# First batch's queries of the local attention moved into the recurrence's tail, second batch's turned X loaded at the stage's start

## The chip, the cores and the metric

The kernel runs on one core of a Trainium2 chip. The metric is the device time of one execution in microseconds (us), the median of the runs shown. One more execution was taken by the hardware profiler; all rows below come from that one.

## What is computed

A two-layer transformer on X of 8 batches x 512 tokens x 256 features, float32. Layer 0 is a gated recurrence with local attention, then an attention over the batch positions with a mixture of experts; layer 1 is a retention layer and a SwiGLU. Only the first part matters here:

```python
G = sigmoid(einsum(Xp, w_G) + b_G)            # 8 heads, E = 4 rows of gates
K, V = einsum(Xp, w_K), einsum(Xp, w_V)
A = 1 - minimum(G.sum(heads), 1)
nK, nV = scan(A, G*K, init_K), scan(A, G*V, init_V)   # the recurrence, over time with stride L = 32
uk, uv = windows of L = 32 of recK, recV for each token
Q = einsum(Xp, w_Q)                           # the queries: 8 heads x 64
probs = softmax(Q . uk / sqrt(64))            # over E*L = 128 keys
Y = (probs . uv) @ w_O
```

## The kernel before, in words

`build` runs stages one after the other, each in a `Block` of its own, with a barrier of all engines between two blocks. The two stages here are `recurrence` and `window_attention`.

**recurrence** goes over 32 tiles of 128 tokens in a software pipeline written by hand (`stream`): in step t PE makes keys and values of tile t (`keys_values`, L463), turns X of tile t+1, transposes the sums of tile t-3 (`sums_turned`, L485), makes the sums of tile t-2 (`sums`, L474) and turns the decays of tile t. ScalarE (ACT) evacuates: `summed` (L543, sums_of) and `decays` (L556, AT); it also issues half of the DMAs that deal K and V out by groups of 16 tokens (`deal`, L551; SP issues the others, L370). GpSimd (POOL) spreads the gates (`spread`, L417) once a dealt tile has landed, and opens the scan; VectorE (DVE) scans (L631). Three peeled steps, t = NT = 32, 33 and 34, drain the pipeline: in them only the sums of tiles 30 and 31 and the transposes and scans of 29 to 31 are left. In steps 32 and 33 PE also does `warm(8)` (L500): eight products of the identity into psKV[1], which nobody reads, between `sums_turned` and `sums`. The stage's last instruction is the scan of tile 31. During the stage SP loads the window attention's weights and, at 71 us, the turned X of batch 0 into XS.

**window_attention** goes over 8 batches x 8 pairs of blocks of 32 tokens (p = 0 to 63). A batch needs 13 makes: the queries of 8 heads (`make` "Q", L743: XS times wq, evacuated with scale 1/8 into QT by ACT, L840) and 5 groups of turned values ("V", L747: transposes of Rec, evacuated by ACT, L844). The makes of batch 0 all stand ahead of the loop, in four PSUM banks in turn (`opening`); those of batch t+1 are spread over the eight steps of batch t by the tables `early` and `late`. In a step PE runs in this order: `scores(p)` (L762 the mask, L768 the products), an early make, `transposes(p-1)` (L780), a projection, `values(p-2)` (L793, L799), a late make. Step 0 has no early make and the late make of batch 1's first queries; step 1 has the early make of its second head. `scores(p)` waits for all four exponentials of step p-1, since psS is one buffer; `scores(0)` also waits for two casts by POOL (L722, L723), behind `clear_finished`, which clears the semaphores of the stage before. ACT's order in a step is: YT, the early make's evacuation, four exponentials (L854), the late make's evacuation.

SP loads XS for batch t once all 13 makes of batch t-1 are issued, for batch 1 too:

```python
for t in range(1, NB):
    sp.wait_ge(b_ready, t * MADE)
    sp.dma_start(XS[:, :, :], k.xT_dram[:, :, t * T:(t + 1) * T]).then_inc(x_ready, 16)
```

Of the kernel before, what the change touches and what calls it, by code (L numbers as in the profile page):

```python
# [25 lines left out]
P = 128  # L26
# [155 lines left out]
class WindowWeights:  # L182


    def __init__(self, k, ctx):
        self.wq = k.sb(ctx, "wq", [P, KC, H0 * DK])
        self.wo = k.sb(ctx, "wo", [P, 4, D])
        self.hidden = k.sb(ctx, "w_hidden", [P, 2, 2, QUERIES * E0])
        self.query = k.sb(ctx, "w_query", [P, P])
        self.K2 = k.sb(ctx, "K2", [P, 2, WIN, E0])  # L190
        self.XS = k.sb(ctx, "XS", [P, KC, T])
        self.loaded = k.sem(ctx, "w_weights")
        self.x_ready = k.sem(ctx, "w_x_ready")
        self.k_copied = [k.sem(ctx, f"w_k_copied{r}") for r in range(2)]
        self.a = k.a
        self.k = k
# [81 lines left out]
def recurrence(k, w, following):  # L278
# [10 lines left out]
    with ExitStack() as ctx:  # L289
# [19 lines left out]
        psS = k.ps(ctx, "psSums", [P, NG // 2, P])  # L309
        s_ready, s_evac = k.sem(ctx, "r_s_ready"), k.sem(ctx, "r_s_evac")  # L310
        xn_ready, t_ready, t_evac = k.sem(ctx, "r_xn_ready"), k.sem(ctx, "r_t_ready"), k.sem(ctx, "r_t_evac")
        g_added, g_exp, g_gate = k.sem(ctx, "r_g_added"), k.sem(ctx, "r_g_exp"), k.sem(ctx, "r_g_gate")
# [130 lines left out]
        def _(pe):  # L443
# [4 lines left out]
            def turned(c):  # L448
                pe.wait_ge(xn_ready, c.t + 1)
                pe.wait_ge(t_evac, c.t)  # L450
                for h in range(KC):
                    mm = pe.transpose(psT[:, h, :], XN[:, c.x, h * P:(h + 1) * P], k.ident[:, :])
                mm.then_inc(t_ready, 1)
# [41 lines left out]

            def warm(times):

                pe.wait_ge(kv_evac, NT * NP + NP)
                for _ in range(times):
                    pe.matmul(psKV[1][:, 0:P], k.ident[:, :], k.ident[:, :], start=True, stop=True)  # L500

            def step(i, s, has):
                if has(0):
                    keys_values(Tile(i, s, 0))
                if has(1):
                    turned(Tile(i, s, 1))
                if has(-3):
                    sums_turned(Tile(i, s, -3))
                if isinstance(i, int) and NT <= i * TS + s < NT + 2:
                    warm(8)  # L510
                if has(-2):
                    sums(Tile(i, s, -2))
                if has(0):
                    decays_turned(Tile(i, s, 0))
# [4 lines left out]
        def _(act):  # L519
# [20 lines left out]
            def summed(c):  # L540
                act.wait_ge(s_ready, c.t + 1 + 2)
                act.wait_ge(c_ready, c.t)
                nc.scalar.copy(sums_of[:, :, :], psS[:, :, :]).then_inc(s_evac, 1)  # L543

            def deal(c):

                act.wait_ge(kv_evac, c.t * NP + NP + NP)
                act.wait_ge(g_gate, c.t + 1 + 1)
                act.wait_ge(s_ready, c.t + 1)
                for g in range(NG // 2, NG):  # L550
                    act.dma_start(KD[:, c.x, g, :], KV[g * GT:(g + 1) * GT, c.x, :, :]).then_inc(dealt[c.x], 16)  # L551
# [6 lines left out]
            def step(i, s, has):  # L558
                if has(0):
                    exponential(Tile(i, s, 0))  # L560
                    for n in range(NP):
                        kept(Tile(i, s, 0), n)
                if has(1):
                    turned(Tile(i, s, 1))
                if has(-2):
                    summed(Tile(i, s, -2))
                if has(0):
                    deal(Tile(i, s, 0))
                    decays(Tile(i, s, 0))
# [87 lines left out]
def window_attention(k, w):  # L657
# [14 lines left out]
    order = [at[w] for w in range(IN_T) for at in (early, late) if w in at]  # L672
    MADE = len(order)
    assert MADE == H0 + NV and QB == L0 == 2 * QUERIES
    scale = 1.0 / 8.0
    with ExitStack() as ctx:
        k.open_stage(ctx)
        wq, wo, K2, XS, weights, x_ready = w.wq, w.wo, w.K2, w.XS, w.loaded, w.x_ready
        QT = [k.sb(ctx, f"QT{r}", [P, NQ, H0, QUERIES]) for r in range(2)]
        V = [k.sb(ctx, f"V{r}", [P, NQ + 1, DK]) for r in range(2)]  # L680
# [28 lines left out]
        @block.sync  # L709
        def _(sp):  # L710
            for t in range(1, NB):
                sp.wait_ge(b_ready, t * MADE)
                sp.dma_start(XS[:, :, :], k.xT_dram[:, :, t * T:(t + 1) * T]).then_inc(x_ready, 16)
                if t >= 2:
                    sp.wait_ge(s_ready, (t - 1) * IN_T)
                    w.copy_keys(sp, t)
# [13 lines left out]
        def _(pe):  # L730
            pe.wait_ge(weights, 64)

            def make(t, n, bank=psB, banks=1):

                what, part = order[n]
                if t * MADE + n >= banks:
# [78 lines left out]

            for n in range(MADE):
                make(0, n, opening[n % len(opening)], len(opening))
# [16 lines left out]
        def _(act):  # L834

            def made(t, n, bank=psB):
                what, part = order[n]
                act.wait_ge(b_ready, t * MADE + n + 1)
# [26 lines left out]

            for n in range(MADE):
                made(0, n, opening[n % len(opening)])
# [1713 lines left out]
```

## Time and profile before

| | us |
|---|---|
| median of 3 runs (lowest, highest) | 1612.85 (1606.38, 1615.53) |
| the profiled execution, its own time | 1612.78 |
| its span, first to last instruction | 1610.8 |
| recurrence ends, window attention's PE starts | 207.56, 208.04 |
| window attention's first scores | 219.02 |
| PE busy, whole span | 94% |
| mean granted TensorE clock (1 is 2.4 GHz, 0.5 is 1.2 GHz) | 0.971 |

PE is TensorE's matmuls, PEld its weight loads, DVE VectorE, ACT ScalarE, POOL GpSimd, SP SyncE; ACTq and SPq are DMA issues by those engines. A float32 matmul of L743, L463, L474 or L500 shows as two instructions. The end of a matmul is modelled; starts are safer to reckon with. L12 is line 12 of the kernel before.

### The profile page before, as it was taken

The numbers are of one execution on the slowest core, as the hardware profiler recorded it, in microseconds if no ns is written. First come the engines' busy times: TensorE is split into PE (matmuls) and PEld (weight loads), VectorE is DVE, ScalarE is ACT, GpSimd is POOL, SyncE is SP. The second block draws the span as 40 slices with busy tenths as digits, with TensorE's granted clock in tenths as the row PEclk, the third lists the DMA queues.
The fourth block names the chain that finished last, engine by engine and source line by source line (L and its number), as shares of the span: only waits on it lengthen the run. The fifth ranks groups of instructions, "written<-read, shape, count | busy, mean of one in ns | idle before, by whom it ended". The sixth has DMA issues, their size and how long they took to land. (4 is left out here: it accounts for less than half of the span.)

```text
span 1610.8 us, 37062 instructions
## 1 busy us (share of the span) xinstructions
PE 1514.3 (94%) x13466; PEld 1246.1 (77%) x13466; DVE 922.5 (57%) x2286; ACT 610.4 (38%) x1838; POOL 683.6 (42%) x818
## 2 busy tenths in 40 slices
PE   7999989999999887788699999979999999999998
PEld 5777657777777466777699999967888888888887
DVE  6555435555556869965645555336555565565552
ACT  3444445555555653455311111113333333333331
POOL 3322223333333879960633334136454545454431
PEclk9999999999999998897899999989999999999999
DMA  7665501111100010124242222210000000000000
GB/s 210 156 148 115 118 14 29 29 29 29 48 10 18 1 53 21 52 84 156 78 135 66 74 71 69 60 50 24 21 30 20 29 20 29 20 29 20 24 8 14
DMA packets 91850, 89.03 MB, mean 55 GB/s; under 512 B 11760, under 2 KB 81520, under 8 KB 90960
## 3 DMA queue, kind: packets, MB, share of 16 engines
q1 hardware_dynamic: 52176, 45.30, 10.1%
q10 hardware_dynamic: 33072, 24.38, 5.2%
q0 software_dynamic: 6480, 17.70, 4.0%
q8 instruction: 79, 1.29, 0.3%
q14 instruction: 43, 0.35, 0.1%
HBM read 43.57 MB, written 22.02 MB: 41 GB/s over the span
## 5 line engine op out<-in xcount | busy, mean ns | idle before, releaser
L726 POOL TENSOR_TENSOR probs<-probs,rs 128x384 f32<-128x384 f32 x128 | 103.3, 828 | 196.0 <-DVE rs L891 195.9
L2095 PE MATMUL n_psS<-f_XT,wgu 128*128 128x128 f32 x1536 | 182.2, 275 | 0.9 <-ACT f_XT L2215 0.8
L2095 PEld LDWEIGHTS n_psS<-f_XT,wgu 128*128 128x128 f32 x1536 | 176.6, 192 | 1.7 <-ACT f_XT L2215 1.6
L1753 POOL DMA_INDIRECT XE<-token_rows,held x71 | 71.3, 1004 | 160.9 <-PE e_psX L1772 144.9
L1782 PE MATMUL e_psH<-e_XT,e_W 128*128 128x128 f32 x1136 | 133.0, 275 | 0.8 <-DVE e_W L1854 0.8
L1782 PEld LDWEIGHTS e_psH<-e_XT,e_W 128*128 128x128 f32 x1136 | 129.8, 192 | 1.1 <-DVE e_W L1854 1.0
L1792 PE MATMUL e_psY<-w_experts,e_HT 128*128 x568 | 128.4, 379 | 0.0
L1823 ACT ACTIVATE e_HT<-e_psH 128x512 f32<-128x512 f32 x71 | 42.3, 597 | 215.3 <-PE e_psH L1782 215.3
L463 PE MATMUL psKV<-wkv,XT 128*128 128x384 f32 (+1 forms) x384 | 119.1, 460 | 0.6 <-ACT XT L534 0.6
L887 DVE TENSOR_REDUCE nm<-psS 128x2 f32<-128x384 f32 x128 | 65.4, 552 | 94.4 <-PE psS L768 93.8
L1792 PEld LDWEIGHTS e_psY<-w_experts,e_HT 128*128 128x128 f32 x568 | 105.2, 190 | 12.9
L854 ACT ACTIVATE probs<-psS,nm 128x192 f32<-128x192 f32 x256 | 104.4, 424 | 24.0 <-DVE nm L887 24.0
L1854 DVE COPY e_W<-w_experts 128x1024 f32 x71 | 72.2, 1026 | 58.6 <-PE e_psH L1782 56.8
L2315 POOL TENSOR_TENSOR n_inv<-n_var,n_mhalves 128x16 f32<-128x16 f32 x32 | 95.8, 2993 | 19.9 <-DVE n_var L2437 19.8
L463 PEld LDWEIGHTS psKV<-wkv,XT 128*128 128x128 f32 x384 | 70.5, 190 | 33.4 <-ACT XT L534 1.3
L1025 POOL TENSOR_TENSOR prodS<-w_experts 128x256 f32<-128x256 f32 x112 | 86.2, 800 | 23.8 <-ACT w_experts L1198 16.6
L2374 DVE TENSOR_TENSOR n_ST<-n_psS,causal 128x512 f32<-128x512 f32 x128 | 79.4, 683 | 25.3 <-PE n_psS L2054 25.3
L2165 PE MATMUL n_psQK<-wd,f_HT 128*128 128x256 f32 x384 | 88.4, 380 | 1.8 <-DVE f_HT L2395 1.3
L1030 POOL TENSOR_TENSOR prodV<-a_PR,w_experts 128x256 f32<-128x256 f32 x112 | 75.1, 700 | 29.0 <-issue 27.1
L2165 PEld LDWEIGHTS n_psQK<-wd,f_HT 128*128 128x128 f32 x384 | 72.7, 190 | 12.0 <-DVE f_HT L2395 2.2
L2295 POOL DMA_INDIRECT YG<-expert_out,cidx x60 | 60.3, 1005 | 33.2 <-POOL cidx L2291 24.1
L897 DVE COPY PT<-psP 128x384 f32<-128x384 f32 x128 | 70.5, 551 | 4.8 <-PE psP L780 4.5
(296 smaller groups left out, 3307.3 us busy)
## 6 DMA issues: line engine op xcount, KB each, us to landing
expert_out<-YE ACTq DMA_DIRECT2D x35, 256.0 KB, 2.1
KD<-KV ACTq DMA_DIRECT2D x128, 66.0 KB, 2.6
KD<-KV SPq DMA_DIRECT2D x128, 66.0 KB, 2.5
w_experts<-in_w ACTq DMA_DIRECT2D x10, 512.0 KB, 4.1
K<-Rec SPq DMA_DIRECT2D x8, 544.0 KB, 6.2
X<-in_x SPq DMA_DIRECT2D x8, 512.0 KB, 6.6
x_turned<-XT SPq DMA_DIRECT2D x32, 128.0 KB, 2.1
XS<-x_turned SPq DMA_DIRECT2D x8, 512.0 KB, 4.7
```

Source lines behind the costliest of these rows:

```text
L463: mm = pe.matmul(psKV[n][:, 0:last - h0 * P], XT[:, c.u, h, :], wkv[:, h, h0 * P:last], start=(h == 0), stop=(h == KC - 1))
L726: nc.gpsimd.tensor_tensor(probs[:, g % 4, :, :], probs[:, g % 4, :, :], bc(rs[:, g % 4, :].unsqueeze(2), [P, 2, KEYS]), ALU.mult).then_inc ...
L854: nc.scalar.activation(probs[:, g % 4, u, :], both[:, u, i, :], ACT.Exp, bias=nm[:, u, i:i + 1], accum_out=sums[:, g % 4, u:u + 1]).then_i ...
L1025: return eng.tensor_tensor(fwd(dst), q, bc(kk, [P, NKV, QG, HD]), ALU.mult)
L1030: return eng.tensor_tensor(fwd(dst), bc(p, [P, NKV, QG, HD]), bc(v, [P, NKV, QG, HD]), ALU.mult)
L1782: mm = pe.matmul(psH[g % 2][j][:, m, :], W1[:, j, kc, m * P:(m + 1) * P], XT[:, g % 2, kc, j * P:(j + 1) * P], start=(m == 0 and kc == 0), ...
L1792: mm = pe.matmul(psY[g % 2][:, j, :], HT[:, g % 2, j, m, :], w2[:, m * D:(m + 1) * D], start=(j == 0 and m == 0), stop=(j == tiles(g)[-1] ...
L1854: nc.vector.tensor_copy(W1[:, j, :, :].rearrange("p k n -> p (k n)"), w[:, bass.ds(expert(g * 2 + j), 1), 0:KC * FE].rearrange("p a n -> p ...
L2095: mm = pe.matmul(bank[:, m * P:(m + 1) * P], wgu[:, h, f:f + P], FT[:, h, :], start=(m == 0 and h == 0), stop=(m == HALF - 1 and h == KC - ...
L2165: mm = pe.matmul(psY, HT[:, m, :], wd[:, m, :], start=(m == 0), stop=(m == M - 1))
L2315: nc.gpsimd.tensor_tensor(inv[:, :], var[:, :], mhalves[:, :], ALU.pow).then_inc(inverse_done, 1)
L2374: nc.vector.tensor_tensor(ST[:, r, :, :, :].rearrange("p c a t -> p (c a) t"), psS[r][:, :].rearrange("p (n t) -> p n t", t=P), bc(causal[ ...
```

## The change

Three things are done. `QT0`, the buffer of the even batches' queries, is allocated ahead of both stages. In the recurrence's peeled steps `warm` is replaced by the queries of batch 0, three PSUM banks in turn: heads 0 and 1 in step 32, heads 2 and 3 in step 33 (both where `warm` stood, ahead of `sums`), head 4 in step 34 ahead of `sums_turned`, heads 5, 6 and 7 behind it; ACT evacuates them ahead of `summed` of its step. The window attention then opens with the five groups of values only. And SP no longer waits ahead of batch 1's load of XS.

```diff
+        self.QT0 = k.sb(ctx, "QT0", [P, T // L0, H0, QUERIES])
...
+        q_ready, q_evac = k.sem(ctx, "r_q_ready"), k.sem(ctx, "r_q_evac")
+        queries_at = {(NT, 0): (0, 1), (NT + 1, 0): (2, 3), (NT + 2, 0): (4,), (NT + 2, 1): (5, 6, 7)}
...  recurrence, PE
-            def warm(times):
-                pe.wait_ge(kv_evac, NT * NP + NP)
-                for _ in range(times):
-                    pe.matmul(psKV[1][:, 0:P], k.ident[:, :], k.ident[:, :], start=True, stop=True)
+            def first_queries(h):
+                if h == 0:
+                    pe.wait_ge(following.loaded, 64)
+                    pe.wait_ge(following.x_ready, 16)
+                    pe.wait_ge(kv_evac, NT * NP + NP)
+                if h >= NP:
+                    pe.wait_ge(q_evac, h - NP + 1)
+                for c in range(KC):
+                    tokens = following.XS[:, c, :].rearrange("p (b u t) -> p b u t", u=2, t=QUERIES)
+                    for u in range(2):
+                        mm = pe.matmul(psKV[h % NP][u * DK:(u + 1) * DK, 0:T // 2], following.wq[:, c, h * DK:(h + 1) * DK],
+                                       tokens[:, :, u, :], start=(c == 0), stop=(c == KC - 1), skip_group_check=True)
+                mm.then_inc(q_ready, 1)
...
+                t = i * TS + s if isinstance(i, int) else 0
+                if t == NT + 2:
+                    for h in queries_at[t, 0]:
+                        first_queries(h)
                 if has(-3):
                     sums_turned(Tile(i, s, -3))
-                if isinstance(i, int) and NT <= i * TS + s < NT + 2:
-                    warm(8)
+                if NT <= t < NT + 2:
+                    for h in queries_at[t, 0]:
+                        first_queries(h)
                 if has(-2):
                     sums(Tile(i, s, -2))
+                if t == NT + 2:
+                    for h in queries_at[t, 1]:
+                        first_queries(h)
...  recurrence, ACT
+            def first_queries(h):
+                act.wait_ge(q_ready, h + 1)
+                nc.scalar.activation(following.QT0[:, :, h, :], psKV[h % NP][:, 0:T // 2].rearrange("d (b t) -> d b t", t=QUERIES),
+                                     ACT.Copy, scale=0.125).then_inc(q_evac, 1)
...
+                if NT <= t < NT + 3:
+                    for h in queries_at[t, 0]:
+                        first_queries(h)
                 if has(-2):
                     summed(Tile(i, s, -2))
+                if t == NT + 2:
+                    for h in queries_at[t, 1]:
+                        first_queries(h)
...  window_attention
+    first_order = [("Q", h) for h in range(H0)] + [("V", n) for n in range(NV)]
-        QT = [k.sb(ctx, f"QT{r}", [P, NQ, H0, QUERIES]) for r in range(2)]
+        QT = [w.QT0, k.sb(ctx, "QT1", [P, NQ, H0, QUERIES])]
...  SP
             for t in range(1, NB):
-                sp.wait_ge(b_ready, t * MADE)
+                if t >= 2:
+                    sp.wait_ge(b_ready, t * MADE)
...  PE
-            pe.wait_ge(weights, 64)
+            pe.sem_inc(b_ready, H0)
-                what, part = order[n]
+                what, part = order[n] if t else first_order[n]
-            for n in range(MADE):
+            for n in range(H0, MADE):
                 make(0, n, opening[n % len(opening)], len(opening))
...  ACT
+            act.sem_inc(b_evac, H0)
-            for n in range(MADE):
+            for n in range(H0, MADE):
                 made(0, n, opening[n % len(opening)])
```

## Rows read from the trace of the kernel before

**Rows 1.** The page's first line.

```profile
span 1610.8 us, 37062 instructions
```

**Rows 2.** Windows: stretch, length, busy us of PE, PEld, DVE, ACT, POOL; granted clock; DMA.

```profile
219.00:223.00 4.00, 1.28 (x14) 0.98 (x16) 1.35 (x4) 1.72 (x8) 0.80 (x2) 1.00 0.42 131
223.00:227.00 4.00, 4.00 (x26) 2.17 (x22) 1.02 (x2) 0.38 (x1) 0.81 (x2) 0.58 0.00 0
...
260.00:300.00 40.00, 40.00 (x521) 29.33 (x518) 22.09 (x59) 22.13 (x100) 12.90 (x16) 1.00 0.11 29
```

**Rows 3.** Timeline, recurrence's tail: start, us, engine, line, operation, count [idle before, releaser].

```profile
195.56 4.34 ACTq L551 DMA_DIRECT2D KD<-KV  x4
...
200.50 0.58 ACT L543 COPY sums_of<-psSums 128x512 f32<-128x512 f32 x1
...
201.13 0.66 PE L485 MATMUL psC<-ident,sums_of 128*128 128x128 f32 x4 [1.55 <-ACT sums_of L543]
...
201.62 1.95 PE L500 MATMUL psKV<-ident 128*128 128x128 f32 x16
...
202.03 1.06 POOL L417 TENSOR_TENSOR GB<-own,KD 128x512 f32<-128x512 f32 x1 [0.76 <-DMA KD<-KV]
...
203.50 1.09 PE L474 MATMUL psSums<-KD,GB 128*64 128x128 f32 x16
204.64 0.59 ACT L543 COPY sums_of<-psSums 128x512 f32<-128x512 f32 x1 [3.57 <-PE psSums L474]
...
205.28 0.66 PE L485 MATMUL psC<-ident,sums_of 128*128 128x128 f32 x4 [0.69 <-ACT sums_of L543]
...
206.21 1.35 DVE L631 TENSOR_TENSOR_SCAN Rec<-AT,psC 128x128 f32<-128x128 f32 x4
```

**Rows 4.** Timeline, the window attention's opening.

```profile
208.04 1.08 PE L743 MATMUL psB<-XS,wq 128*64 128x256 f32 x8 [2.10 <-PEq L289]
...
209.17 0.39 ACT L840 ACTIVATE QT<-psB 128x256 f32<-128x256 f32 x1 [3.94 <-PE psB L743]
...
209.79 1.06 PE L743 MATMUL psO<-XS,wq 128*64 128x256 f32 x8
...
210.56 0.30 POOL L723 CAST query<-w_query 128x128 bf16<-128x128 f32 x1
...
210.79 0.66 PE L747 MATMUL psO<-ident,Rec 128*128 128x128 f32 x4
...
211.37 1.08 PE L743 MATMUL psB<-XS,wq 128*64 128x256 f32 x8
```

**Rows 5.** Timeline, steps p = 0 to 2 of the window attention.

```profile
218.57 0.59 SPq L713 DMA_DIRECT2D XS<-x_turned  x1
...
219.02 0.28 PE L762 MATMUL psS<-hidden,query 64*128 64x256 bf16 x2 [0.49 <-ACT QT L840]
...
221.80 0.42 ACT L854 ACTIVATE probs<-psS,nm 128x192 f32<-128x192 f32 x1
...
222.65 1.08 PE L743 MATMUL psB<-XS,wq 128*64 128x256 f32 x8 [2.70 <-DMA XS<-x_turned]
223.67 0.39 PE L762 MATMUL psS<-hidden,query 64*128 64x256 bf16 x2
...
227.28 0.38 ACT L840 ACTIVATE QT<-psB 128x256 f32<-128x256 f32 x1 [3.12 <-PE psB L743]
...
229.33 0.28 PE L762 MATMUL psS<-hidden,query 64*128 64x256 bf16 x2 [0.28 <-ACT probs L854]
...
230.20 0.66 PE L747 MATMUL psB<-ident,Rec 128*128 128x128 f32 x4
```

**Rows 6.** Windows, columns as in rows 2: stretches before and in falls of the clock.

```profile
204.00:208.00 4.00, 1.25 (x16) 0.77 (x12) 1.55 (x5) 0.59 (x1) 0.00 (x0) 1.00 0.00 0
...
735.00:757.00 22.00, 16.10 (x74) 14.37 (x74) 11.40 (x116) 12.15 (x29) 0.67 (x2) 0.53 0.40 134
1087.00:1090.00 3.00, 1.60 (x28) 1.17 (x20) 2.78 (x8) 0.37 (x1) 2.27 (x3) 1.00 0.00 0
```

More of the change, by code:

```diff
@@ L564, in step @@
                     turned(Tile(i, s, 1))
+                t = i * TS + s if isinstance(i, int) else 0
+                if NT <= t < NT + 3:
+                    for h in queries_at[t, 0]:
+                        first_queries(h)
                 if has(-2):
                     summed(Tile(i, s, -2))
+                if t == NT + 2:
+                    for h in queries_at[t, 1]:
+                        first_queries(h)
                 if has(0):
@@ L834, in _ @@
         def _(act):
+            act.sem_inc(b_evac, H0)
             def made(t, n, bank=psB):
-                what, part = order[n]
+                what, part = order[n] if t else first_order[n]
                 act.wait_ge(b_ready, t * MADE + n + 1)
```

## The prediction

> **What bounds the kernel now.** The sum is made against the profiled execution, whose span is 1610.8 us [rows 1] and whose own time is 1612.78, so 2.0 us lie around the span; the median of the runs is 1612.85, the same for this purpose. The change touches some 35 us in the middle of that span and leaves everything behind it as it is, so I read three views in this order. First the windows of the local attention: in 260 to 300 us PE is busy for all of 40.00 us at a granted clock of 1.00 [rows 2], and the timeline shows no waits of PE from step p = 2 (229.33 us) on. From there the stage is bound by PE's order of work, so whatever time is gained at the scores of p = 2 reaches the end of the stage, and behind the barriers also the end of the kernel: the later stages start relative to the one before. That gives the yardstick: **the start of scores(2), 229.33 now** [rows 5]. Then the timeline of the recurrence's tail, which is a chain and not bound by an engine [rows 3]: the last four DMAs that ACT issues are out at 195.56 + 4.34 = 199.90, they land and POOL spreads the gates at 202.03 to 203.09, PE makes the sums at 203.50, ACT copies them at 204.64, PE transposes at 205.28, DVE scans from 206.21 to 207.56. Last the timeline of the opening and of the first steps [rows 4, 5]: PE starts at 208.04 (0.48 us behind the last scan), makes 13 groups, and the first scores start at 219.02, 10.98 us later.
>
> **The tail, with the queries in it.** Two queries start 209.79 - 208.04 = 1.75 us apart, that is 0.875 each at full clock [rows 4]; one `warm(8)` holds PE for 203.50 - 201.62 = 1.88 us [rows 3]. So heads 0 and 1, and heads 2 and 3, take 0.13 us less than what they replace: nothing. What costs is ACT. Its copies of the queries take 0.39 us each [rows 4]. Those of heads 0 and 1 stand behind the DMA issue and AT and ahead of `summed(30)`, which starts at 200.50 now: it slips by 0.6 to 0.8 us (two copies, overlapped or not). Then `sums_turned(30)` slips from 201.13 to 201.8, and the last sums, behind heads 2 and 3, from 203.50 to 204.0 or 204.1. The gates are spread by 203.09, so they don't decide; now the end of `warm` does, after the change the queries do. Copy of the sums 1.14 us later (204.64 - 203.50), at 205.2; the copies of heads 2 and 3 fit ahead of it. Head 4 lies on PE in the time of that copy, 205.0 to 205.9; the last transposes start at 205.9 instead of 205.28 and the last scan ends at 208.2 instead of 207.56. This is no longer what ends the stage: heads 5, 6 and 7 start behind the transposes at 205.9 + 0.49 (201.62 - 201.13), head 7 at 206.4 + 1.75 = 208.1, its copy 1.13 us later (209.17 - 208.04) at 209.2, ended at 209.6. **The barrier opens 2.0 us later than now**, and PE starts the next stage at 210.1. Bounds: 1.6, if ACT's two copies overlap fully and PE is never held, to 2.8, if each of heads 4 to 7 has 0.2 us of a semaphore's delay. The nearest row for all of it is the opening itself, where the same matmuls and copies run, so I take the middle.
>
> **The opening.** Eight of 13 makes go. Five groups of values are left; one takes 0.58 us where it stands between queries (210.79 to 211.37) [rows 4], so the last one starts by 210.1 + 4 x 0.58 = 212.4, is through PE about 0.4 later and copied by 213.1. Beside it POOL: its last cast ends at 210.56 + 0.30 = 210.86 [rows 4], 2.82 us behind PE's start, hidden now under the queries and **exposed after**: 210.1 + 2.8, plus 0.1 to 0.2 for two more semaphores to clear and until PE sees it: 213.1. Both ends meet; if the values were free, the casts would still hold the scores. So scores(0) start 3.0 us behind PE's start instead of 10.98, a gain of 8.0, less 2.0 for the barrier: at 213.1, **5.9 us earlier**.
>
> **The load of XS.** SP issues it as the block opens, at 210.1; now 222.65 - 218.57 = 4.1 us pass from issue to the first query that reads it [rows 5]. It is there at 214.2, when scores(0) (0.87 us, 229.33 to 230.20) are through PE. PE's wait of 2.70 us for it [rows 5] falls to 0.2. What is late next is ACT: the last exponential of p = 0 ends at 221.80 + 0.42, 3.2 us behind scores(0), and with the signal scores(1) can't start before 213.1 + 3.35 = 216.45. Now they start at 223.67, because the late query stands ahead of them. So 7.2 us by scores(1): the early load gives 1.3 of the 2.7 us. If it took 2.2 us more (its own issue is 0.59 long and nothing else is on the queues, so I don't expect that), 0.7 us would be lost again.
>
> **The clock in step 1.** Behind the wait for XS the granted clock falls: 1.28 us of PE's work in 219 to 223, then 0.58 on the mean of 223 to 227 [rows 2], which is 1.2 GHz for most of it. In those us PE makes the second head's queries, and ACT's exponentials of p = 1 wait for their copy, which starts only at 227.28; scores(2) come 2.05 us behind that copy, at 229.33, 5.66 us behind scores(1) [rows 5]. With the clock kept up: scores(1) 216.45, the query 0.87 later at 217.3, its copy 1.13 later at 218.45, scores(2) 2.05 later at **220.5**. Against 229.33 that is 8.8 us.
>
> The sum: barrier +2.0, opening -8.0, XS -1.3, clock -1.6 (5.66 - 4.05), together -8.8 by the unrounded starts. The time is 1612.8 - 8.8 = 1604.0.
>
> **Does the clock hold?** This is where I choose. After the change PE has work in 213.1 to 215.2 (scores(0) and a query), then 1.2 us of nothing, and ahead of it short gaps at the barrier (about 1.0) and behind the values (0.5). The rows speak both ways. In 204 to 208 PE was busy for only 1.25 of 4.00 us and the clock stayed at 1.00; in 1087 to 1090 it was busy for 1.60 of 3.00 and the clock was at half right behind it [rows 6]. The new gaps are shorter than the 2.70 that preceded the fall now, so I give holding the better chance, but not by much. The Trainium skill, page TensorE: Matmul & The Clock Gate (section on the HAM clock gate), says that the monitor runs free of the kernel, so that the place of a change moves from run to run; by that rule some executions would have this fall and others not. The two times are those of the forecast and the first rival, and the trace of one execution can't show it.
>
> **The rivals.** (1) The clock falls in the opening all the same. For: the 1087 to 1090 row and the gaps. Then step 1 takes its 5.66 us as now, scores(2) start at 216.45 + 5.66 = 222.1, the gain is 7.2 and the time 1605.6. (2) The hand-over costs more: head 7's copy and the barrier 1 us later than reckoned, the load of XS at the slow end (0.7) and the clock low too: gain 5.5, time 1607.3. For: head 4 stands in the critical chain ahead of the last transposes. Against: PE is otherwise idle there for 0.69 us. (3) The other side: the clock falls already in the tail and stays at half through it. Between 735 and 757 it stayed at 0.53 for 22 us although PE was busy for 16.10 of them [rows 6]; and the change puts some 7 us of PE work in 201.8 to 209. At half clock this work takes 14 us, the values and scores some 3 more, and the early queries 1.5: about 12 us on the path against the 8.8 gained, so 1616. It decides from about 9 us of lengthened PE work on. Against: the clock was 1.00 through the whole tail with less PE work than the change gives it [rows 6]. (4) The change doesn't do what it says, since what moves only fills PE where it would be idle: if the queries' 7 us lengthened the tail fully, the gain would be one microsecond of stalls and the clock, under 3: 1610. Against: PE is idle for 1.55 + 0.69 + 2.10 us there and does 3.8 us of `warm` [rows 3, 4], so 8.1 us of room take 7.0 us of queries.
>
> **How the numbers follow.** Chances: forecast (1604.0) 0.52, rival 1 (1605.6) 0.34, rival 2 (1607.3) 0.08, rivals 3 and 4 0.03 each. The three runs of before lie from 1606.4 to 1615.5, so a median of few runs carries 2 to 3 us either way; half a per cent, about what a measurement of this kernel can tell from no change, is 8.1 us, that is 1604.7. The forecast falls just beyond that bound and the first rival just inside. With the scatter the forecast is beyond it 6 times in 10, rival 1 4 times, rival 2 hardly: 0.31 + 0.14 + 0.02 = 0.47 for faster, 0.02 for slower (rival 3 with scatter above it) and 0.51 for within. The range runs from 1599.5 (barrier only 1.6 later and 4 of scatter) to 1609.5 (rival 2 and 2 of scatter).
>
> **What the profile after would show.** Right: the first queries' copy behind AT near 200.5, the last scan's end near 208.2 but the last copy of QT near 209.6; the opening's PE start near 210.1; scores(0) about 3.0 us behind it, released by POOL's cast or the last copy of V; no wait of PE on XS over 0.5 us; scores(0) to scores(1) 3.35 us; scores(2) at 220.5 and a granted clock of 1.00 from 216 to 220. Wrong would be a copy of the sums later than 201.5, a barrier past 211, scores(1) to scores(2) of 5 us or more (rival 1), a tail at 0.5 (rival 3), or a stage behind this one whose own length changed by more than 2 us, which nothing in the change explains.

## The result, and the profile after

| | before | after |
|---|---|---|
| median (lowest, highest), us | 1612.63 (1606.38, 1615.53), 7 runs | 1600.06 (1596.19, 1604.63), 7 runs |
| ratio, 95% interval | | 0.9927 (0.9912 to 0.9942) |
| the profiled execution's span | 1610.8 | 1596.9 |
| mean granted clock | 0.971 | 0.973 |

The kernel is 12.6 us faster by the medians, and 11.8 us by the ratio, 0.7%. The forecast was 1604.0, 8.8 us faster, in a range from 1599.5 to 1609.5. The sign held, and the range by 0.6 us; the gain was a third to a half larger than forecast. Five more executions of the changed kernel in a later comparison (label a0 below) gave 0.9914 (0.9900 to 0.9927), so the excess isn't an accident of seven runs.

The timeline of the changed kernel's tail and opening answers to [rows 3] and [rows 4]. Columns as there; L563 is the copy of the sums, L567 the new copy of a query, L510 the new queries, L488 and L663 the transposes and the scan.

```profile
194.40 0.59 ACT L563 COPY sums_of<-psSums 128x512 f32<-128x512 f32 x1 [0.93 <-PE psSums L477]
194.48 3.66 ACTq L576 DMA_DIRECT2D KD<-KV  x4
198.25 0.60 ACT L581 ACTIVATE AT<-psA 128x512 f32<-128x512 f32 x1 [3.26 <-DVE Rec L663]
198.74 0.66 ACT L567 ACTIVATE QT<-psKV 128x256 f32<-128x256 f32 x2
199.27 0.60 ACT L563 COPY sums_of<-psSums 128x512 f32<-128x512 f32 x1
...
200.29 1.06 POOL L420 TENSOR_TENSOR GB<-own,KD 128x512 f32<-128x512 f32 x1 [0.78 <-DMA KD<-KV]
...
202.29 1.04 PE L477 MATMUL psSums<-KD,GB 128*64 128x128 f32 x16
...
204.12 0.66 PE L488 MATMUL psC<-ident,sums_of 128*128 128x128 f32 x4
204.71 2.81 PE L510 MATMUL psKV<-XS,wq 128*64 128x256 f32 x24
...
205.05 1.36 DVE L663 TENSOR_TENSOR_SCAN Rec<-AT,psC 128x128 f32<-128x128 f32 x4
...
207.57 0.38 ACT L567 ACTIVATE QT<-psKV 128x256 f32<-128x256 f32 x1 [0.48 <-PE psKV L510]
208.23 0.59 SPq L747 DMA_DIRECT2D XS<-x_turned  x1
...
208.42 0.63 PE L781 MATMUL psB<-ident,Rec 128*128 128x128 f32 x4 [0.90 <-ACTq L870]
...
210.66 0.22 ACT L880 COPY V<-psB 128x64 f32<-128x64 f32 x1
...
211.07 0.30 POOL L757 CAST query<-w_query 128x128 bf16<-128x128 f32 x1
```

To be seen: the two copies of queries stand between AT and the copy of the sums, which starts 1.02 us behind AT (0.50 before). The gates are spread by 201.35, but the sums start only at 202.29, when the queries of heads 2 and 3 are through. The last scan ends at 206.41, the last query's copy at 207.95, and that opens the barrier: PE's first values start at 208.42. Then V is copied by 210.88 and the cast ends at 211.37, so it is the cast that holds the scores.

The steps p = 0 to 2, which answer to [rows 5], PE's timeline:

```profile
211.51 0.29 PE L796 MATMUL psS<-hidden,query 64*128 64x256 bf16 x2 [1.05 <-POOL query L757]
...
212.38 1.08 PE L777 MATMUL psB<-XS,wq 128*64 128x256 f32 x8
214.86 0.28 PE L796 MATMUL psS<-hidden,query 64*128 64x256 bf16 x2 [1.39 <-ACT probs L890]
...
215.72 1.08 PE L777 MATMUL psB<-XS,wq 128*64 128x256 f32 x8
...
218.90 0.28 PE L796 MATMUL psS<-hidden,query 64*128 64x256 bf16 x2 [0.28 <-ACT probs L890]
```

No wait for XS is left; scores(1) come 3.35 us and scores(2) another 4.04 us later. The two executions don't start alike (the copy of the sums of tile 29 starts at 195.48 before and 194.40 after, ahead of the first moved query), so I reckon from that copy: scores(2) 33.85 us behind it before, 24.50 after, **9.35 us gained**. In spans 13.9 us were gained: 1.1 ahead of the change, 9.35 by scores(2), none from there to the last scores of the local attention, and 3.5 behind them, in later stages, whose code is untouched. The question for the experiments was whether these 3.5 us belong to the change.

The windows answer to [rows 2]: the granted clock stayed at 1.00 in the first steps, with PE busy for 2.61 and 3.72 of 4 us.

```profile
212.00:216.00 4.00, 2.61 (x28) 1.49 (x26) 1.51 (x5) 1.99 (x9) 1.32 (x2) 1.00 0.02 4
216.00:220.00 4.00, 3.72 (x34) 2.28 (x31) 2.23 (x7) 2.27 (x10) 1.57 (x3) 1.00 0.00 0
```

### The profile page after: what moved, and what is told of

Read it like the earlier page. It is cut to its first block and busy times, and to the rows that moved or that the text cites. A ratio compares the mean times of both kernels' runs of the same rounds, so it can differ in the third digit from the quotient of the medians.

```text
span 1596.9 us, 36997 instructions
## 1 busy us (share of the span) xinstructions
PE 1504.0 (94%) x13434; PEld 1239.9 (78%) x13434; DVE 923.3 (58%) x2286; ACT 610.0 (38%) x1838; POOL 684.0 (43%) x818
```

## The experiments

My theory had two parts: the local gain is the sum of the forecast's terms, and the rest comes from where the clock's falls lie in later stages. The rival: the later stages became shorter for a reason of the code. The table gives for each profile (one execution of each kernel) the time from the copy of the sums of tile 29 to scores(2), the time from the last scores of the local attention to the end of the span (added products taken off), and the comparison, which rests on all executions of the kernel, 5 to 12 of them. Each time is a difference of two times in the trace. In b10's profile the clock fell once more than in the others, ahead of the opening (last section).

```
kernel                      copy to    last scores   ratio to before
                            scores(2)  to the end    (95% interval)
before                        33.85      1105.6
b0, before again              33.00      1106.0      0.9999 (0.9989-1.0009)
after                         24.50      1102.1      0.9927 (0.9912-0.9942)
a0, changed kernel again      23.71      1101.6      0.9914 (0.9900-0.9927)
e1, early load only           30.45      1101.8      0.9982 (0.9970-0.9994)
e2, queries only              26.72      1105.1      0.9929 (0.9914-0.9944)
e7, clock kept up             33.30      1101.3      0.9982 (0.9970-0.9995)
e5, other slots               22.98      1103.9      0.9926 (0.9913-0.9940)
e6, other slots and casts     22.77      1104.8      0.9934 (0.9921-0.9947)
d1, after + 5 products late   23.69      1101.3      0.9943 (0.9930-0.9957)
d9, after + 40 products late  23.71      1105.4      0.9998 (0.9987-1.0009)
b5, before + 5 late           32.77      1105.0      1.0007 (0.9994-1.0020)
b10, before + 10 late         34.44      1106.6      1.0009 (0.9992-1.0026)
```

**Both kernels again.** No edit.

> The changed kernel once more, unaltered. My theory: the gain has three parts, of which only the first belongs to the change: 8.8 to 9.4 us by the scores of step 2 of the local attention (reckoned from the tail's start), and the rest of what the first profile showed (13.9 us of span) is the phase of the clock at the kernel's start and in later stages. Then this profile shows the same 14.0 +- 0.7 us from the copy of sums_of of tile 29 to PE's start of the next stage, 3.1 us to scores(0), 3.35 and 4.05 us to scores(1) and scores(2), while the position attention (first q_XT product to first use of XE, 263.6 us before, 261.4 in the first profile after) may lie anywhere from 260 to 265. Rival: the change shortens later stages too; then it is again 261 to 262 there and the ratio 0.992 to 0.993.

> The kernel before once more, unaltered, as the null of the comparison. My theory: ratio 1.000 +- 0.002, and its profile differs from the first one of before by 1 to 4 us, at the kernel's start and in the position attention (263.6 us in the first), by how often the clock falls; the local attention's opening is the same within 0.5 us (10.98 us to scores(0), then 4.65 and 5.66). Rival (later stages are longer before than after for a reason of the code): 263 to 264 us again in the position attention.

The second pair gives 33.00 - 23.71 = 9.3 us, as the first. From the copy to PE's start of the next stage it is 13.2 us in a0 (14.02 in the first profile; I had expected 14.0 +- 0.7, so it lies just outside). The reason stands on ScalarE, whose four DMA issues behind the copy took 4.34 us in the first profile of before, 3.66 in the first of after, and 2.74 in both of the second pair. Here are b0's, and the copy of the next sums:

```profile
194.78 2.74 ACTq L551 DMA_DIRECT2D KD<-KV  x4
...
198.85 0.58 ACT L543 COPY sums_of<-psSums 128x512 f32<-128x512 f32 x1 [0.63 <-PE psSums L474]
```

With the short issues that copy waits 0.63 us for PE in b0; in the first profile of before it stood right behind AT on ScalarE. Nine of the 13 profiles have 2.7 us for the issues, and the 4.34 that the forecast was read from are the longest. In the first pair both sides are 0.8 us longer (33.85 and 24.50): after, by the issues alone; before, by 0.5 up to PE's start and 0.3 in the first steps. That the two differences agree so well is in part chance.

The later part again differs, by 4.4 us, and the comparison of the kernel before with itself is 0.9999. The excess is reproducible for these two kernels. My theory missed twice here: the position attention (first product with q_XT to first with XE) took 263.8 us in b0, 0.3 from the first profile, where I had expected 1 to 4 us of scatter, and 259.7 us in a0, just outside my 260 to 265. The rival was left standing.

**The early load alone.** Odd batches use a second buffer, as batch 0's queries still read the first in this kernel's opening.

```diff
+        XS2 = [XS, k.sb(ctx, "XSodd", [P, KC, T])]
...
-                sp.wait_ge(b_ready, t * MADE)
-                sp.dma_start(XS[:, :, :], k.xT_dram[:, :, t * T:(t + 1) * T]).then_inc(x_ready, 16)
+                if t >= 2:
+                    sp.wait_ge(b_ready, t * MADE)
+                sp.dma_start(XS2[t % 2][:, :, :], k.xT_dram[:, :, t * T:(t + 1) * T]).then_inc(x_ready, 16)
...
-                        tokens = XS[:, c, :].rearrange("p (b u t) -> p b u t", u=2, t=QUERIES)
+                        tokens = XS2[t % 2][:, c, :].rearrange("p (b u t) -> p b u t", u=2, t=QUERIES)
```

> The kernel before with the second part of the change alone: batch 1's turned X is loaded at the start of the local attention, into a buffer of its own (odd batches use it), since batch 0's queries still read the first one. My theory: PE's wait of 2.70 us for XS is gone, scores(1) 3.4 instead of 4.65 us behind scores(0), and without the idle time the clock stays at 1.00 in step 1, so scores(2) follow in 4.05 instead of 5.66 us: 2.9 us in all, ratio 0.9982. Rival, the transfer was hidden anyway or the clock falls all the same: 1.3 us or less, ratio 0.999 to 1.000.

PE's timeline of this kernel, scores(0) to scores(2):

```profile
219.68 0.28 PE L764 MATMUL psS<-hidden,query 64*128 64x256 bf16 x2 [0.49 <-ACT QT L842]
...
223.03 0.28 PE L764 MATMUL psS<-hidden,query 64*128 64x256 bf16 x2 [1.40 <-ACT probs L856]
...
227.07 0.28 PE L764 MATMUL psS<-hidden,query 64*128 64x256 bf16 x2 [0.27 <-ACT probs L856]
```

3.35 and 4.04 us: both terms, the wait (1.3) and the clock (1.6), are there. From the copy it is 33.4 (mean of before's two) - 30.45 = 3.0 us, or 2.6 us against b0, whose DMA issues were as short as here. The ratio is the forecast's 0.9982; the profiled execution is 2.5 us faster than the median of its eleven, and its later part is 4 us shorter than before's.

**The queries alone.** The changed kernel with SP's wait put back.

```diff
-                if t >= 2:
-                    sp.wait_ge(b_ready, t * MADE)
+                sp.wait_ge(b_ready, t * MADE)
```

> The changed kernel without the early load: SP waits again for all 13 makes of batch 0, which PE now has issued some 2.2 us after it starts. My theory: scores(0) as after the change (3.1 us behind PE's start), the load is issued about 2.3 us behind PE's start and lands 4.1 later, so PE waits about 2.2 us for it; scores(1) come 4.2 instead of 3.35 us behind scores(0); with the clock kept scores(2) follow in 4.05 (total 0.9 us worse than the changed kernel, ratio to before 0.993), with the clock fallen in 5.7 (2.5 us worse, 0.994). Rival: the early load is worth its whole 2.7 us of wait.

```profile
211.93 0.59 SPq L746 DMA_DIRECT2D XS<-x_turned  x1
```

```profile
212.95 0.28 PE L795 MATMUL psS<-hidden,query 64*128 64x256 bf16 x2 [1.04 <-POOL query L756]
216.03 1.60 PE L776 MATMUL psB<-XS,wq 128*64 128x256 f32 x8 [2.14 <-DMA XS<-x_turned]
217.56 0.39 PE L795 MATMUL psS<-hidden,query 64*128 64x256 bf16 x2
219.16 1.41 PE L776 MATMUL psB<-XS,wq 128*64 128x256 f32 x8
...
222.67 0.28 PE L795 MATMUL psS<-hidden,query 64*128 64x256 bf16 x2 [0.28 <-ACT probs L889]
```

```profile
216.50:219.00 2.50, 2.50 (x16) 1.47 (x12) 0.00 (x0) 0.38 (x1) 1.22 (x2) 0.50 0.02 7
```

The load, PE's timeline and a window behind the wait: PE waits 2.14 us for XS (2.2 expected), the granted clock is 0.50 behind it (1.60 us for the first query, 1.41 for the next, 1.08 at full clock), scores(2) come 9.72 us behind scores(0) instead of 7.39. That is the fallen case, 2.3 us worse than the changed kernel; 33.4 - 26.7 = 6.7 us locally. The rival, which gave the load its whole 2.7 us of wait, comes near that number, but the wait delays scores(1) by only 1.26 us (4.61 instead of 3.35), part of it already the low clock; the other 1.07 us come in step 1. The ratio of 0.9929 is 11.4 us, far more than 6.7; its six runs spread from 1598.5 to 1605.4, and the profiled one is the slowest of them. Where the other five found their time isn't shown, as they have no trace.

**The clock by itself.** The kernel before with products of the identity in the wait for XS.

```diff
                     values(p - 2)
+                if p == 0:
+                    for _ in range(20):
+                        pe.matmul(psO[:, 0, 0:P], k.ident[:, :], k.ident[:, :], start=True, stop=True)
                 if following < NB and at in late:
```

> The kernel before (queries in the opening, late load of XS), with 20 products of the identity, which nobody reads, put on PE between scores(0) and the wait for XS. It isolates the clock. My theory: the wait is as long in sum (scores(1) 4.65 us behind scores(0)), but the granted clock stays at 1.00 in step 1, so scores(2) come 4.05 instead of 5.5 to 5.66 us behind scores(1): 1.5 to 1.6 us, ratio 0.999. Rival (step 1 is paced by ScalarE or by the gates of PE's order, not by the clock): 5.5 us or more stay, ratio 1.000.

PE's timeline, and the window that answers to the second of [rows 2]:

```profile
217.83 0.28 PE L762 MATMUL psS<-hidden,query 64*128 64x256 bf16 x2 [0.49 <-ACT QT L843]
...
218.69 4.73 PE L832 MATMUL psO<-ident 128*128 128x128 f32 x40
...
224.37 0.28 PE L762 MATMUL psS<-hidden,query 64*128 64x256 bf16 x2
...
228.42 0.28 PE L762 MATMUL psS<-hidden,query 64*128 64x256 bf16 x2 [0.28 <-ACT probs L857]
```

```profile
223.00:227.00 4.00, 4.00 (x36) 2.48 (x35) 1.19 (x3) 1.02 (x4) 0.00 (x0) 1.00 0.00 0
```

I sized the filler wrongly: eight products are 1.88 us, so twenty are 4.7 and not the length of the wait, and scores(1) come at 6.54 instead of 4.65. But the question is answered: with the clock at 1.00 scores(2) follow in 4.05 us, not in 5.3 to 5.7 as in the four profiles of before, b0, b5 and b10, so step 1 was paced by the clock. Over all profiles: where the load is late and PE idle in the wait (before, b0, b5, b10, e2) the clock fell there, five of five; where it is early, or PE busy (after, a0, d1, d9, e5, e6, e1, e7), none of eight. And this kernel shows something I had not asked. Locally it gains nothing (33.30 against 33.85 and 33.00), and yet it is faster by 2.9 us, interval 0.8 to 4.8.

**Other slots for the queries.** One table for PE and one for ScalarE:

```diff
...
-        queries_at = {(NT, 0): (0, 1), (NT + 1, 0): (2, 3), (NT + 2, 0): (4,), (NT + 2, 1): (5, 6, 7)}
+        made_at = {(NT, 0): (0, 1), (NT, 1): (2,), (NT + 1, 0): (3, 4), (NT + 1, 1): (5,), (NT + 2, 0): (), (NT + 2, 1): (6, 7)}
+        read_at = {(NT, 0): (), (NT, 1): (0, 1, 2), (NT + 1, 0): (3, 4), (NT + 1, 1): (5,), (NT + 2, 0): (), (NT + 2, 1): (6, 7)}
...
```

> The changed kernel with the queries placed otherwise in the tail: heads 0, 1 ahead of the sums of step 32 and head 2 behind them, heads 3, 4 ahead and 5 behind those of step 33, heads 6, 7 behind the last transposes; ScalarE copies heads 0 to 2 behind the copy of the sums of tile 30, not ahead. Theory: the last copy of a query ended 1.5 us behind the last scan (207.95 against 206.41) and the early copies held the sums by 0.5 us, so the barrier opens 1.5 to 1.7 us earlier: 12.4 us from the copy of the sums of tile 29 to PE's next start instead of 14.0, ratio to before 0.9905. Rival: the last four issues of ScalarE and the scan behind them set the end of the stage anyway, and nothing is gained.

**And the casts first.** e5, and in the local attention's GpSimd block:

```diff
-            k.clear_finished()
             pool.wait_ge(weights, 64)
             nc.gpsimd.tensor_copy(hidden[:, :, :, :], w.hidden[:, :, :, :]).then_inc(cast, 1)
             nc.gpsimd.tensor_copy(query[:, :], w.query[:, :]).then_inc(cast, 1)
+            k.clear_finished()
```

> The same slots, and GpSimd makes its two casts ahead of clearing the finished semaphores. Theory: scores(0) waited 1.05 us for the cast after the change, while the last copy of V ended 0.63 us before them; with the cast early they start 2.6 us behind PE's start instead of 3.1, so 0.5 us on top of the other slots: 2.1 us in all against the changed kernel, ratio 0.990. Rival: scores(0) wait for something else (the weights' signal or V) and the 3.1 us stay.

Of e5, the copy, the new start of PE, and scores(0):

```profile
195.20 0.59 ACT L561 COPY sums_of<-psSums 128x512 f32<-128x512 f32 x1 [0.93 <-PE psSums L478]
```

```profile
207.70 0.63 PE L779 MATMUL psB<-ident,Rec 128*128 128x128 f32 x4 [0.90 <-ACTq L868]
...
210.79 0.28 PE L794 MATMUL psS<-hidden,query 64*128 64x256 bf16 x2 [1.05 <-POOL query L755]
```

Of e6:

```profile
208.01 0.63 PE L779 MATMUL psB<-ident,Rec 128*128 128x128 f32 x4 [0.90 <-ACTq L868]
...
210.53 0.28 PE L794 MATMUL psS<-hidden,query 64*128 64x256 bf16 x2 [0.47 <-ACT V L878]
```

In e5 it is 12.50 us from the copy to PE's start (12.4 expected; 12.86 in e6), and with the casts first 2.52 instead of 3.09 us to scores(0), now released by the last copy of V. Part of that isn't the slots. The 12.4 were reckoned from the first profile's 14.02, with its DMA issues of 3.66 us; e5's took 2.74, and of the changed kernel a0, d1 and d9 have 2.7 too, with 13.2 us. Against them the slots give 0.7 us, not 1.5. By scores(2), e5 is 0.7 us ahead of a0, d1 and d9; e6, with 3.92 us of issues, is 1.7 ahead of the first profile. But the time doesn't improve: ratios of 0.9926 and 0.9934, where 0.9905 and 0.990 were expected, against 0.9927 and 0.9914 for the changed kernel. In the two profiles the later part took 1103.9 and 1104.8 us instead of 1101.6 to 1102.1, which is more than the local gain. The intervals, 2 us to either side, are too wide to tell a gain of 0.7 us from none.

**Moving the later stages alone.** Products of the identity ahead of the last projection of the local attention: 5 and 40 in the changed kernel (d1, d9), 5 and 10 in the kernel before (b5, b10).

```diff
+                if p == PAIRS + 3:
+                    for _ in range(40):
+                        pe.matmul(psB[:, 0:P], k.ident[:, :], k.ident[:, :], start=True, stop=True)
                 if p >= 4:
                     project(p // 2 - 2, p % 2)
```

> The changed kernel with five products of the identity (8 took 1.88 us, so 1.2 us) on PE ahead of the last projection of the local attention; all later stages start 1.2 us later and are otherwise the same. It asks where the 3 us come from that the median gained beyond the 9.3 us up to scores(2). Theory A (place of the clock's falls): the position attention, 282.0 and 282.3 us from last scores to first use of XE in two profiles of before, 279.8 and 278.1 after, depends on where the later falls lie in it, so shifting it by 1.2 us changes its length too: the total is not +1.2 but anywhere from -1 to +4 against the changed kernel's 1599.6. Theory B (the later stages are shorter for a reason of the code): the position attention stays at 278 to 280, and the time is 1600.8 +- 0.8, ratio to before 0.9930.

> The changed kernel with 40 products of the identity (0.235 us each, 9.4 us) on PE ahead of the last projection of the local attention. That puts every later stage back to about where it stood before the change (scores of step 2 were 9.3 us earlier, reckoned from the tail). Theory A (some 3 us of the measured gain come from where the clock's later falls lie, which the shift moved): with the shift undone they come back, the position attention takes 282 us again (without the added products) and the time is 1612 +- 1.5, ratio 1.000. Theory B (a reason in the code of the later stages, or the tail and opening are worth more than their rows say): the position attention stays at 278 to 280 and the time is 1599.6 + 9.4 = 1609, ratio 0.998.

> The kernel before with five products of the identity (1.2 us) at the same place. Theory A: the sum isn't +1.2 us but differs from it by up to 4 us either way, since the later falls of the clock move in their stages; the local attention up to the products is unchanged. Theory B: 1612.0 + 1.2 = 1613.2, ratio 1.0007.

> The kernel before with ten products of the identity (2.35 us) at the same place. Theory A: again not +2.35 us; together with the one of five products the time need not even rise with the work added, and some shift gives a time below 1612. Theory B: 1614.4, ratio 1.0015.

PE's timeline of d9 gives what the 40 products cost, 514.45 - 505.52 = 8.9 us:

```profile
505.52 9.10 PE L862 MATMUL psB<-ident 128*128 128x128 f32 x80
514.45 1.03 PE L846 MATMUL psZ<-wo,YT 128*128 128x256 f32 x4
```

d9 is the test. It puts the changed kernel's later stages back to within 2 us of where they were, and with the 8.9 us taken off they are 1105.4 us long again, like before's 1105.6 and 1106.0, while the local part keeps its gain (23.71). Its ratio of 0.9998 (0.9987 to 1.0009) is what theory A gave (1.000) and leaves out theory B's 0.998, if narrowly. The median of 1610.4 is between the two times that I had written down (1612 and 1609), nearer to B's; the executions of before in this comparison had a median of 1611.7, and by the ratios d9 lies 11.4 and 13.5 us above the two comparisons of the changed kernel, with 8.9 us of work added. By the intervals each of these two differences is good to some 3 us (an estimate), so the second shows the excess and the first alone would not. b5 and b10 moved the sum by about the work added (1.1 and 1.5 us for 1.1 and 2.2), d1 by 2.6 to 4.7 for 1.1 (its profile, with 1101.3, is the fastest of its five executions, and b10's, with 1106.6, the slowest of its twelve); they don't tell the theories apart, and b10's "some shift gives a time below 1612" did not happen.

Split at the first product that reads XE, where the mixture of experts begins, the later part shows that d9 is as long as before, but not by the same stretches:

```
kernel    last scores to XE   XE to the end
before         281.9             823.7
b0             282.4             823.7
after          279.8             822.3
a0             278.1             823.5
d9             285.7             819.6
```

Theory A had 282 us for d9's position attention and theory B 278 to 280; both missed. What moves is where the clock falls. The matmuls behind the local attention are the same ones in the same order in all profiles, 8190 of them from the first product with q_XT on, so two traces can be laid side by side, start by start. From before to after the distance changes by 3.5 us, and all of it at matmuls and waits that in one of the two traces lie in a stretch at half clock or within 0.3 us of one, about a ninth of the time; from b0 to a0 it changes by 4.4, of which 3.9 there; from after to d9 by 3.2 the other way, again all of it there. From before to d9, 3.0 us are added at the falls between 735 and 786 us, and 4.1 taken away in the retention layer at 1070 to 1094, counted in before's time.

Here is one place where the clock fell in one execution and not in the other, in the position attention. Windows of before, of the changed kernel at the same instructions (11.5 us earlier), and of d9:

```profile
565.00:568.00 3.00, 1.28 (x8) 0.81 (x6) 2.93 (x4) 1.35 (x4) 3.00 (x6) 1.00 0.27 34
568.00:572.00 4.00, 3.75 (x10) 2.14 (x9) 3.96 (x6) 2.57 (x7) 3.08 (x4) 0.57 0.66 241
```

```profile
553.50:556.50 3.00, 1.28 (x8) 0.80 (x6) 2.93 (x4) 1.35 (x4) 3.00 (x5) 1.00 0.15 40
556.50:560.50 4.00, 3.75 (x18) 2.50 (x18) 4.00 (x6) 2.86 (x7) 4.00 (x6) 1.00 0.65 237
```

```profile
564.00:567.00 3.00, 1.05 (x7) 0.62 (x5) 2.97 (x4) 1.70 (x5) 3.00 (x6) 1.00 0.42 91
567.00:571.00 4.00, 3.98 (x9) 2.32 (x10) 3.93 (x6) 2.51 (x6) 2.36 (x3) 0.57 0.53 194
```

And the same group of four matmuls, before and after:

```profile
568.37 2.91 PE L1102 MATMUL o_psLQ<-wqkv,q_XT 128*128 128x384 f32 x4 [0.25 <-ACT q_XT L1193]
```

```profile
556.87 1.56 PE L1138 MATMUL o_psLQ<-wqkv,q_XT 128*128 128x384 f32 x4 [0.26 <-ACT q_XT L1229]
```

The instructions and the idle time ahead of them are alike, 1.28 us of PE's work in three in both; in one the clock falls behind them and they take 2.91 us, in the other it doesn't and they take 1.56. With the stage moved back (d9) the fall is back. The last of [rows 6], in the retention layer, is another. Behind its 1.60 us of work in three the clock fell before:

```profile
1090.00:1094.00 4.00, 4.00 (x39) 3.08 (x41) 0.72 (x3) 2.01 (x7) 3.76 (x4) 0.58 0.00 0
```

and behind 1.59 us of the same work it stayed up after the change:

```profile
1074.50:1077.50 3.00, 1.59 (x34) 1.17 (x23) 2.82 (x8) 0.37 (x1) 2.08 (x3) 1.00 0.00 0
1077.50:1081.50 4.00, 4.00 (x48) 2.97 (x47) 1.83 (x6) 1.97 (x6) 3.76 (x3) 1.00 0.01 4
```

In the profile of before the clock is at half in nine stretches of the position attention and in two of the retention layer. Most are there in every profile, some are missing, shorter or longer.

## Why the prediction was right, and where it was wrong

- **The barrier, +2.0:** right for the execution that it was read from, too much for most. 12.56 to 14.02 (+1.5) in the first pair, 12.04 to 13.23 (+1.2) in the second. In the first pair ScalarE's DMA issues took 4.34 us before and 3.66 after. Reckoned from AT, the copy behind them, PE starts the next stage at 8.04 us before and at 10.17 after: +2.1, with the sums' copy pushed by 0.5 us (0.6 to 0.8 forecast), the last scan's end by 0.6, and head 7's copy ended at 9.7 (9.6). The queries and not the gates decide when the last sums start, and head 7's copy ends the stage, as written. What the sum took from one execution was the long issue: where it takes 2.7 us, the copies of heads 0 and 1 fall into time in which ScalarE waited for PE, and the term is 1.1 to 1.5 us (11.7 to 12.1 us in b0, b5, b10, e1 and e7, 13.2 in a0, d1 and d9).
- **The opening, 10.98 to 3.0:** 3.09, released by GpSimd's cast, as written. e6 shows that the cast was the bound.
- **The load of XS, -1.3, and the clock, -1.6:** 3.35 and 4.04 us instead of 4.65 and 5.66, within 0.01 us of what was forecast (3.35, 4.05); e1 has them alone. The clock held, which I had given 0.52. The Trainium skill, page TensorE: Matmul & The Clock Gate (section on the HAM clock gate), has the monitor run free of the kernel, and I read from it that some executions would fall and others not; the five profiles with a fall and the eight without show no such mixture in this place, which follows the wait. In the later stages falls did differ between two executions of the same kernel (after and a0).
- **The sum by scores(2), -8.8:** -9.35 and -9.3; the half us more is about what the barrier's term was too high by.
- **The step that failed is the yardstick:** "whatever time is gained at the scores of p = 2 reaches the end of the stage, and behind the barriers also the end of the kernel". To the end of the stage it does: 285.8 us from scores(2) to the last group of projections in every profile without products there. Behind the barriers it does not come through unchanged: the later stages were 3.5 and 4.4 us shorter at their new place, and longer again when moved back. I had seen falls of the clock in 735 to 757 and used them for one rival only, in the tail; that the falls all through the later stages change with their start was missing from the sum, as a term of some us: 1101.3 to 1106.6 in the table, from 4 us under before's own length to 1 over it. The prediction's own sign of being wrong, a later stage changed by more than 2 us, did appear: the position attention, from its first product with q_XT to the first with XE, took 263.6 and 263.8 us before, 261.4 and 259.7 after. That the range held was luck: it had 4 us of room for scatter on that side, not for this term, and a0's median of 1598.5 would lie outside it.
- Rivals 2 to 4 did not happen. Rival 1 did not happen after the change, but is what e2 does.

What stays open: what fixes, for one kernel, where the falls lie. The two profiles of before have the same later length within 0.4 us, with the falls at the same instructions, though the start of each execution differs by up to 1 us. The two after differ by 0.5 us in the sum, but by 1.7 us one way up to XE and 1.2 the other way behind it. Of the 3.5 to 4.4 us, 3.5 to 3.9 lie in or beside stretches at half clock; the other 0.5 us of a0 lie elsewhere. The position attention's first transposes also waited for a load (ln1b), 0.2 or 0.3 us in a0 and b0, but 0.9 us in e7, 1.3 in b10 and 1.8 in b5, so the later parts of these three hold up to 1.7 us that are not the clock. Why ScalarE's four DMA issues take 2.7 us in one execution and 4.3 in another is not known.

## What to carry to other kernels

Work moved into idle time of a serial tail is worth its full length where it was exposed, less what its evacuations add to the chain: here 8 us for 1.2 to 2.1, by how long ScalarE was held by its DMA issues in that execution. Read such a chain in more than one execution before sizing it. A wait of one engine is priced by what is late next (1.3 of 2.7 us here), but add what the idle time does to the clock of the work behind it (1.6 us). And where later stages have gaps in which the clock falls, a gain of a few us ahead of them can arrive with some us added or taken away: to judge such a change, compare the stage itself and move the later stages alone by filler, since the total of one kernel can't tell a local gain of about 1 us (e5, e6) from a shift.

## What the runs showed that I had not expected

A kernel that gains nothing where it was edited is faster by 0.18% (e7, 0.9970 to 0.9995), and two that gain a further 0.7 us or more locally are not measurably faster (e5, e6). In the kernel before the clock can fall already in the gap between two stages: in b10 the granted clock was 0.50 from 207.5 to 210 us, and the first queries of the opening took 1.97 us instead of 1.08.

```profile
207.47 1.97 PE L743 MATMUL psB<-XS,wq 128*64 128x256 f32 x8 [2.11 <-PEq L289]
```

That gap is 2.1 us there, and as long in the profile of before, where the clock stayed up [rows 4].
